# The last chunk's FFN summed in part during its own scans, the rest behind them with four weight places

### What is the reference?

```python
x_dbl = einsum('bld,kd->blk', x, x_proj_w)            # delta_un (128), B (16), C (16)
delta = softplus(einsum('blr,dr->bld', delta_un, dt_proj_w) + dt_proj_b)
state = exp(delta * A) * state + delta * B * x        # along the tokens, 16 states a channel
y = sum over the states of state * C, + x * D_param
x = layernorm(x + y)                                  # over the 2048 channels
out = einsum('bln,nk->blk', x, weight) * scale
v_norm = max(norm(out), EPS)
out = out * (tanh(v_norm) / (v_norm + EPS))
out = out * min(0.99 / max(norm(out), EPS), 1.0)
x = layernorm(x + out)
```

### Which lines change?

The FFN of the first three chunks is as before. For the last chunk each output tile's sum over the input tiles is split. The first 8 to 14 input tiles (those whose `r_b` exists by then; 167 of 256 in all) are summed in steps 72 to 127 of the last chunk's own scans, 3 matmuls a step, evicted by ScalarE as scaled fp32 into buffers that are no longer used (`x_b`, `c_xpw`, `c_dtw`, `u_b`). Behind the last scan the remaining input tiles and the mean term are summed, and VectorE adds the part while it evicts. The remaining weights go to four places (two of them in dead `r_b` slots) instead of two, and the evictions to ten (`g`) instead of two. The transposes of `r_b` to `rT` are issued by step 136, and the mean matmuls of 15 of the 16 tiles are done as their tiles come. The final scaling of the chunk before last moves from ScalarE to GpSimd.

With `P_FFN = 72` and `P_STEP = 3` the numbers of input tiles in the parts (`PART`) are 8, 8, 8, 9, 9, 9, 10, 10, 10, 11, 11, 12, 12, 13, 13, 14.

```diff
+RT_LAST = (119, 119, 120, 120, 121, 121, 123, 123, 125, 125, 127, 127, 128,
+           128, 129, 136)
+S_WR = 100
+P_FFN = 72
+P_STEP = 3
+def partial_tiles():
+    tiles = []
+    for kt in range(NKT):
+        st = P_FFN + sum(tiles) // P_STEP
+        tiles.append(min((st - 16) // NP + 1, NDT - 2))
+    return tiles
+def part_at(st):
+    return min(max(P_STEP * (st - P_FFN), 0), sum(PART))
+def part_done(kt):
+    return P_FFN - (-sum(PART[:kt + 1]) // P_STEP)
+def mean_last(dt):
+    return max(107 + dt, NP * dt + 17)
...
+            if c == LAST and st == S_WR:
+                s.load_w_rest(e, 0)
+                s.load_w_rest(e, 1)
...
-            if c > 0:
+            if 0 < c < NCH:
                 s.sync_tokens(e, c - 1, st)
+            for i in range(NDT):
+                if k == LAST * STEPS + RT_LAST[i]:
+                    s.sync_rt(e, LAST, i)
+            if c == NCH and st == 0:
+                s.load_w_rest(e, 2)
+                s.load_w_rest(e, 3)
+            if c == NCH and st == S_FFN:
+                for kt in range(NKT):
+                    s.sync_et_last(e, kt)
+                    if kt + 4 < NKT:
+                        s.load_w_rest(e, kt + 4)
...
+    def sync_et_last(s, e, kt):
+        S = s.sem
+        n = LAST * NKT + kt
+        e.wait_ge(S["e_ev_v"], kt + 1)
+        if kt == 0:
+            e.wait_ge(S["sq"], LAST * NTB)
+        e.dma_start_transpose(
+            out=s.eT[:, :, kt * 128:(kt + 1) * 128], in_=s.e_last(kt)
+        ).then_inc(S["et1" if n % 2 else "et0"], 16)
...
+    def load_w_rest(s, e, kt):
+        S = s.sem
+        n = PART[kt]
+        if kt < 2:
+            e.wait_ge(S["ffn_mm"], NCH * NKT)
+            e.wait_ge(S["rt_in"], LAST * NDT * 16)
+        elif kt < 4:
+            e.wait_ge(S["part_mm"], NKT - 3 + kt)
+        else:
+            e.wait_ge(S["ffn_mm"], NCH * NKT + kt - 3)
+        e.dma_start(out=s.w_rest(kt)[:, n:NDT, :],
+                    in_=s.wbf_d[kt, :, n:NDT, :]
+                    ).then_inc(S["wr%d" % (kt % 4)], 16)
...
+            hit = r2_at(k, 5)
+            if hit and hit[0] == LAST - 1:
+                s.gpsimd_norm(e, hit[1])
...
+    def gpsimd_norm(s, e, tb):
+        S = s.sem
+        t = s.t
+        col = slice(tb, tb + 1)
+        e.wait_ge(S["nmr"], n_a2(LAST - 1, tb))
+        e.tensor_scalar(s.r2_b[:], s.r2_b[:], t("rq")[:, col],
+                        t("nmr")[:, col], ALU.mult, ALU.add
+                        ).then_inc(S["o_ev_p"], 1)
...
+    def tensor_part(s, e, st):
+        S = s.sem
+        for m in range(part_at(st), part_at(st + 1)):
+            kt = next(q for q in range(NKT) if m < sum(PART[:q + 1]))
+            i = m - sum(PART[:kt])
+            g = NCH * NKT + kt
+            if i == 0:
+                if kt < 2:
+                    e.wait_ge(S["e_ev"], LAST * NKT - 1 + kt)
+                else:
+                    e.wait_ge(S["part_ev"], kt - 1)
+                e.wait_ge(S["w1" if g % 2 else "w0"], (g // 2 + 1) * 16)
+            if i == PART[kt] - 1:
+                e.wait_ge(S["r_ev"], LAST * NDT + i + 1)
+            mm = e.matmul(s.ps_f(kt), s.w_sl[:, g % 2, i, :],
+                          s.r_b[:, (LAST * NDT + i) % NR, :],
+                          start=(i == 0), stop=(i == PART[kt] - 1))
+            if i == PART[kt] - 1:
+                mm.then_inc(S["part_mm"], 1)
...
+    def tensor_rest(s, e):
+        S = s.sem
+        s.ffn_rest(e, 0, PART[0], NDT - 1)
+        s.tensor_mean_last(e, NDT - 1)
+        s.ffn_rest(e, 0, NDT - 1, NDT)
+        s.ffn_rest(e, 1, PART[1], NDT)
+        e.wait_ge(S["mean_ev"], NCH)
+        s.ffn_mean(e, 0)
+        s.ffn_mean(e, 1)
+        s.mrow_mm(e)
+        for kt in range(2, NKT):
+            s.ffn_rest(e, kt, PART[kt], NDT)
+            s.ffn_mean(e, kt)
...
+    def ffn_rest(s, e, kt, first, end):
+        S = s.sem
+        if first == PART[kt]:
+            if kt < 2:
+                e.wait_ge(S["part_ev"], NKT - 1 + kt)
+            else:
+                e.wait_ge(S["e_ev_v"], kt - 1)
+            e.wait_ge(S["wr%d" % (kt % 4)], (kt // 4 + 1) * 16)
+        for dt in range(first, end):
+            e.matmul(s.ps_f(kt), s.w_rest(kt)[:, dt, :],
+                     s.r_b[:, (LAST * NDT + dt) % NR, :],
+                     start=(dt == PART[kt]), stop=False)
...
+            for kt in range(NKT):
+                if k == LAST * STEPS + part_done(kt):
+                    s.scalar_part(e, kt)
...
+    def scalar_part(s, e, kt):
+        S = s.sem
+        e.wait_ge(S["part_mm"], kt + 1)
...
+        e.activation(s.part(kt), s.ps_f(kt), AF.Copy,
+                     scale=s.c_scl[:, kt:kt + 1]).then_inc(S["part_ev"], 1)
...
         for kt in range(NKT):
-            if st == kt_done(kt):
+            if c < LAST and st == kt_done(kt):
...
     def vector_last(s, e, st):
         S = s.sem
         t = s.t
+        if st == S_FFN + 6:
+            for kt in range(NKT):
+                e.wait_ge(S["ffn_mm"], NCH * NKT + kt + 1)
+                e.wait_ge(S["part_ev"], kt + 1)
+                if kt >= 2 * NG:
+                    old = LAST * NKT + kt - 2 * NG
+                    e.wait_ge(S["et1" if old % 2 else "et0"],
+                              (old // 2 + 1) * 16)
+                e.scalar_tensor_tensor(
+                    s.e_last(kt), s.ps_f(kt), s.c_scl[:, kt:kt + 1],
+                    s.part(kt), ALU.mult, ALU.add).then_inc(S["e_ev_v"], 1)
```

More of the change, by code:

```diff
@@ L44 @@
     "cmul", "u_h", "u",
+    "part_mm", "part_ev", "wr0", "wr1", "wr2", "wr3", "e_ev_v", "o_ev_p",
 )
@@ L128, in kt_done @@
     return next(st for st in range(STEPS) if ffn_at(st) >= 17 * (kt + 1))
+def partial_tiles():
[4 more added lines that the diff above has]
+    return tiles
+PART = partial_tiles()
+def part_at(st):
[4 more added lines that the diff above has]
+    return max(107 + dt, NP * dt + 17)
 def tile_u(j):
@@ L234, in r2, with part, part_x, w_rest @@
         return s.r2_late[tb] if c == LAST else s.r2_b[:]
+    def part(s, kt):
+        if kt == 15:
+            return s.u_b[:].rearrange("p s t -> p (s t)").bitcast(F32)
+        if kt in (9, 10):
+            f = s.c_xpw[:].rearrange("p d r -> p (d r)").bitcast(F32)
+            return f[:, (kt - 9) * TL:(kt - 8) * TL]
+        if kt in (12, 13):
+            f = s.c_dtw[:].bitcast(F32)
+            return f[:, (kt - 12) * TL:(kt - 11) * TL]
+        q = s.part_x(kt)
+        return s.x_b[:, q:q + 2, :].rearrange("p s t -> p (s t)").bitcast(F32)
+    def part_x(s, kt):
+        return {0: 16, 1: 18, 2: 20, 3: 22, 4: 0, 5: 2, 6: 4, 7: 6, 8: 8,
+                11: 10, 14: 12}[kt]
+    def w_rest(s, kt):
+        if kt % 4 >= 2:
+            return s.w_sl[:, kt % 2, :, :]
+        q = 12 + 4 * (kt % 4)
+        return s.r_b[:, q:q + 4, :].rearrange("p s (d k) -> p (s d) k", k=128)
+    def e_last(s, kt):
+        return s.g[:, kt % NG, kt // NG % 2, :]
     def t(s, name):
@@ L260, in sync_program @@
             j, p = divmod(k, NP)
-            if c > 0 and st in (2, 3):
+            if 0 < c < NCH and st in (2, 3):
                 s.load_w(e, c * NKT + st - 2)
             for kt in range(2, NKT):
-                if c > 0 and st == kt_done(kt - 2):
+                if 0 < c < NCH and st == kt_done(kt - 2):
                     s.load_w(e, c * NKT + kt)
+            for kt in range(NKT):
+                if c == LAST and st == (part_done(kt - 2) if kt >= 2 else
+                                        kt_done(kt + NKT - 2)):
+                    s.load_w(e, NCH * NKT + kt)
+            if c == LAST and st == S_WR:
+                s.load_w_rest(e, 0)
+                s.load_w_rest(e, 1)
             if k < NK and p - 1 in TP:
@@ L305, in sync_out @@
             e.wait_ge(S["o_ev_v"], tb - 1)
+        elif c == LAST - 1:
+            e.wait_ge(S["o_ev_p"], tb + 1)
         else:
-            e.wait_ge(S["o_ev"], c * NTB + tb + 1)
+            e.wait_ge(S["o_ev"], (c if c < LAST else c - 1) * NTB + tb + 1)
         e.dma_start(out=s.out_d[row:row + 128, :], in_=s.r2(c, tb)
@@ L369, in load_w @@
             e.wait_ge(S["wc%d" % (g % 2)], (g // 2 + 1) * 16)
-        if g >= 2:
+        n = NDT
+        if g >= NCH * NKT:
+            n = PART[g % NKT]
+        if g >= NCH * NKT + 2:
+            e.wait_ge(S["part_mm"], g - NCH * NKT - 1)
+        elif g >= 2:
             e.wait_ge(S["ffn_mm"], g - 1)
-        e.dma_start(out=s.w_sl[:, g % 2, :, :], in_=s.wbf_d[g % NKT]
+        e.dma_start(out=s.w_sl[:, g % 2, 0:n, :],
+                    in_=s.wbf_d[g % NKT, :, 0:n, :]
                     ).then_inc(S["w1" if g % 2 else "w0"], 16)
+    def load_w_rest(s, e, kt):
[11 more added lines that the diff above has]
+                    ).then_inc(S["wr%d" % (kt % 4)], 16)
     def gpsimd_program(s, e):
@@ L386, in gpsimd_program @@
             s.diag_c(e, 0, w)
-        for k in range(NK + S_FFN):
+        for k in range(NK):
             c, st = divmod(k, STEPS)
```

(68 more changed lines are left out.)

### What does the profiler show before the change?

How to read it: one execution, slowest core, us unless ns; L and a number is a source line. 1 busy time by engine, 2 the same in 40 slices (tenths; PEclk the granted TensorE clock), 3 DMA queues, 4 the chain that set the end, 5 groups by cost and what they waited for, 6 DMA issues and landing times.

```text
span 1322.2 us, 26864 instructions; the slowest of 8 cores (1314.5 to 1322.2 us)
## 1 busy us (share of the span) xinstructions
PE 946.2 (72%) x8188; PEld 586.2 (44%) x8336; DVE 1184.8 (90%) x604; ACT 999.9 (76%) x1721; POOL 922.0 (70%) x618
## 2 busy tenths in 40 slices
PE   3566666676699985775788985676799976667870
PEld 0344444454455543443455544444455544444330
DVE  1999999999999999999998999999999999995014
ACT  1567766777777989999776989999677988994154
POOL 2976676768976767889975767889976677884000
PEclk9588887987899998878898998878899998778995
DMA  7499888764589854345589755435688642344943
GB/s 106 97 144 149 129 114 124 122 120 76 121 149 173 175 105 71 83 97 125 109 138 182 160 105 73 82 101 119 109 152 163 149 85 46 87 120 116 204 119 127
DMA packets 334779, 159.58 MB, mean 121 GB/s; under 512 B 310896, under 2 KB 319280, under 8 KB 332336
## 3 DMA queue, kind: packets, MB, share of 16 engines
q1 hardware_dynamic: 325392, 139.90, 52.6%
q0 software_dynamic: 9248, 17.96, 9.9%
HBM read 83.29 MB, written 25.23 MB: 82 GB/s over the span
## 4 chain that ended last, share of the span: by engine, by line
DVE 28%; issue 23%; ACT 22%; PE 8%; SPq 7%; POOL 6%; DMA 5%; ACTq 1%; DVEq 0%; POOLq 0%
DVE h L1123 26%; ACT dae_x L869 11%; ACT dae_x L867 5%; PE pb L773 4%; SPq L362 3%; POOL r_b L564 3%; DMA w_sl<-wbf 2%; DMA uT<-u_b 2%; SPq L317 2%; PE pa L703 1%; POOL g L459 1%; SPq L296 1%; DMA x_b<-xT 1%; ACT r_b L1020 1%; ACT delta L856 1%
## 5 line engine op out<-in xcount | busy, mean ns | idle before, releaser
L1123 DVE TENSOR_TENSOR_SCAN h<-dae_x,state,pa 128x1024 bf16<-128x1024 f32 x384 | 862.2, 2324 | 13.5 <-PE pa L703 11.6
L459 POOL TENSOR_TENSOR g<-h,C_rep 128x1024 bf16<-128x1024 bf16 x320 | 678.0, 2126 | 242.3 <-DVE h L1123 232.2
L703 PE MATMUL pa<-diagB,uT 128*128 128x128 bf16 x4096 | 369.4, 238 | 272.8 <-DVE h L1123 248.7
L867 ACT ACTIVATE dae_x<-delta,c_A 128x512 f32<-128x512 bf16 x512 | 367.2, 717 | 203.7 <-DVE h L1123 202.7
L703 PEld LDWEIGHTS pa<-diagB,uT 128*128 128x128 bf16 x4096 | 281.0, 106 | 462.8 <-issue 450.1
L869 ACT ACTIVATE dae_x<-delta,c_A 128x511 f32<-128x511 bf16 x512 | 361.6, 706 | 0.0
L1123 DVE TENSOR_TENSOR_SCAN h<-dae_x,pa 128x1024 bf16<-128x1024 f32 x128 | 281.2, 2265 | 4.1 <-PE pa L703 3.5
L773 PE MATMUL pb<-r_b,w_sl 128*128 128x512 bf16 x995 | 252.9, 382 | 15.5 <-DMA w_sl<-wbf 13.7
L773 PEld LDWEIGHTS pb<-r_b,w_sl 128*128 128x128 bf16 x1024 | 96.3, 98 | 121.5 <-issue 24.3
L665 PE MATMUL pb<-g,eye_b 128*128 128x512 bf16 x320 | 139.1, 435 | 14.3 <-issue 5.7
L682 PE MATMUL pb<-diagC,hT 128*128 128x128 bf16 x1536 | 135.7, 239 | 0.0
(11 more groups left out here) (127 smaller groups left out, 667.3 us busy)
## 6 DMA issues: line engine op xcount, KB each, us to landing
w_sl<-wbf SPq DMA_DIRECT2D x80, 512.0 KB, 4.1
out<-r_b SPq DMA_DIRECT2D x13, 1024.0 KB, 4.2
x_b<-xT POOLq DMA_DIRECT2D x16, 512.0 KB, 9.1
wbf<-wsw POOLq DMA_DIRECT2D x16, 512.0 KB, 7.0
C_rep<-bcscr SPq DMA_DIRECT2D x20, 256.0 KB, 4.6
hT<-h SPq DMA_TRANSPOSE x192, 3.4
out<-diagB SPq DMA_DIRECT2D x2, 1024.0 KB, 5.1
uT<-u_b SPq DMA_TRANSPOSE x64, 2.8
```

The source lines that it names most:

```text
L459: e.tensor_tensor(s.g[:, g % NG, :, :], s.h[:, p, :, :], s.C_rep[:, GP.index(p), :, :], ALU.mult).then_inc(S["cmul"], 1)
L703: mm = e.matmul(s.ps_b[:, k % 2, n, tb * 128:(tb + 1) * 128], s.uT[:, j % 3, tb, :], s.diagB[:, p, tb, n, :], start=True, stop=True, skip_ ...
L867: e.activation(s.dae_x[:, k % 3, 0, :], s.delta[:, j % 3, :], AF.Exp, scale=s.c_A[:, n:n + 1])
L1123: e.tensor_tensor_scan(s.h[:, p, :, :].rearrange("p n t -> p (n t)"), s.dae_x[:, k % 3, :, :].rearrange("p n t -> p (n t)"), s.ps_b[:, k % ...
```

### What were the times without the change?

| | before |
|---|---|
| time, median of 3 runs | 1328.1 us (1327.4 to 1328.13) |
| profiled execution's own time | 1323.72 us |
| its span (slowest core; cores 1314.5 to 1322.2) | 1322.2 us |
| VectorE busy | 1184.8 us (90%) |
| ScalarE busy | 999.9 us (76%) |
| TensorE busy | 946.2 us (72%) |
| GpSimd busy | 922.0 us (70%) |
| last of the scans' TensorE work ends | 1213.2 us into the span |
| mean granted TensorE clock of the cores | 0.877 to 0.892 |

### What was predicted before the run?

The prediction took the vector engine to bound the scans and, after the last scan, the FFN matmul chain to set the end, with SyncE's queue last after the change: 1328.1 - 35 + 3 = 1296 us, range 1289 to 1307.

### What happened to the run time?

Change in run time: -2.6%.

The changed kernel took 1292.34 us (median of 4 runs, 1290.25 to 1294.0) beside 1327.75 us before (1324.83 to 1328.13). The ratio is 0.9737, with a 95% interval of 0.9717 to 0.9757: 35 us faster. The profiled execution took 1294.0 us and has a span of 1292.4 us on core 0. Runs in which one die was disturbed are left out of the ratios, though not out of the medians.

What follows compares the result with a forecast made beforehand.

Steps and rivals of the forecast that it cites:

- The first step: End after the last scan: 272 FFN matmuls at 226 ns plus weight waits make a 71.6 us chain.
- The second step: End: SyncE's queue then comes last, 16 transposes and 12 weight loads, about 28.5 us; TensorE's work falls 41 us to 24.
- The third step: Start of the end: SyncE's queue can start some 5 us after 1213.2 us, once the first sum is added up.
- The fourth step: Scans: three more matmuls a step fit, ScalarE and GpSimd get tighter; 3 us charged.
- The sum of 35 us in the end, less 3 in the scans: Whole kernel: end 36 us in place of 71.6, a gain of 35, less 3 in the scans: 1296 us.
- The way to a slower kernel: Scans: matmuls at clock 0.81 and evictions delay each of 56 steps over 0.7 us; 40 us lost, about 1333 us.

### Why was the prediction right?

The main cause of the 35 us: the sums of 167 of the last chunk's 256 FFN matmuls were moved from the end, where TensorE set the pace, into the scans, where VectorE does and TensorE was busy 11.6 of 20 us. With all 256 put back behind the last scan and the rest of the change kept, the kernel took 1317.5 us in place of 1292.3: these partial sums (the parts, below) are worth 25 us. Of the other 10 us, about 6 come from the 16 transposes of `r_b`, which now leave SyncE's queue before the end: with these put back too, the ratio to before went from 0.9926 to 0.9971 (1321.3 us). The last 4 us or so belong to what is left: more places for weights and evictions, 15 mean matmuls done ahead, one scaling moved from ScalarE to GpSimd. These were not tested one by one; before, TensorE had waited 4.2 us for weights in the end.

- The first step was that TensorE's FFN work sets the end before, 272 matmuls at 226 ns each with waits for weights, 71.6 us from the first matmul of the token mean to the landing of the last transpose of the FFN's result (`eT`). It held. Without parts the output tiles follow each other every 3.67 us, 17 matmuls at 0.216 us, with no gap, and the time goes up by 25 us.

- The second step was that SyncE's queue comes last in place of TensorE, with 16 transposes and 12 weight loads, some 28.5 us. It held, and it is the step on which the size hung: by the forecast TensorE's work alone fell by 41 us, to 24. From the start of the first `eT` transpose to that of the last the changed kernel takes 27.9 us, in which the queue hardly waits: not at all on four cores, and 3.3 us on the worst. With the 16 transposes of `r_b` back in this queue it was 48.3 us and the kernel 1307.75 us. With the 12 loads issued by ScalarE it was 23.4 us and the kernel 1286.84 us. With 39 matmuls put back on TensorE, 8.4 us of work, the kernel took 1295.3 us, only 3 us more.

- The Trainium skill, "DMA: Bandwidth & Descriptors", in the section "Rules for kernel authors", says that spreading DMAs over several issuing engines gives no bandwidth and saves only the sequencer's issue time. The run with ScalarE's loads agrees: the same bytes, 4.5 us less between the first and the last transpose.

- The third step was the start: the queue can begin with `eT` some 5 us after the scans' last TensorE work, which by the trace of before is 11.7 us after the last scan starts. It was 13.8 us on the mean of the cores, 2 us more than forecast. The transposes of `r_b`, now in the last steps of the scans, stand in the queue before the last `hT` transpose (scan results that TensorE still has to sum) and before the weights of the third and fourth output tile. On core 0 TensorE waited 3.0 us for that `hT`, and 2.8 us for those weights. With the transposes back behind the scans the start came after 10.5 us. So moving them out of the end cost 3.3 us of its start.

- The fourth step was the price in the scans, 3 us. The last scan starts 1.8 us later on the mean of the 8 cores, of one profile each. In two kernels that differ only in the parts (the transposes of `r_b` late in both) it started at 1201.4 us without them and at 1201.5 us with them; with the transposes early, at 1202.2 and 1203.1 us. By these profiles the parts themselves cost about 1 us of scan time or less; the cores of one profile lie about 10 us apart, so a difference of 1 us is not clear of noise.

- The sum of 35 us in the end, less 3 in the scans, gave 1296 us; measured were 36.0 and 1.8 us in the mean of the cores, and 1292.3 us. That the end's 35 came so close is in part luck. The forecast end of 42.7 us after the last scan's start (6.7 to the end of TensorE's scan work, then 36) counts the last transpose's 1.3 us twice, in the queue's 28.5 us and again in the 2.4 us, which run from its issue; it puts the start 2.1 us too early, and has no wait in the queue. With all this it was 1.5 us short of the 44.2 measured. But the end before was also longer than taken: 80.2 us in the mean of the cores, and 78.4 on the one core that was read. Over the whole kernel the cores' spans fell by 33.6 us in the mean, the timed slowest core by 35.4; the fast runs of the changed kernel spread over 3.8 us, and this difference stays unexplained.

- The way to a slower kernel, in which matmuls at the clock of 0.81 and the evictions hold up every scan by 0.7 us, did not come. The clock did not stay at 0.81: from 1120 to 1140 us it was 1.00 with the added matmuls, and VectorE was busy for all 20 us there as before.

- How the parts and the early transposes act together was seen only in the runs. By the ratios, the early transposes alone (no parts) are worth 0.45%, and with the parts 1.25%. The parts are worth 1.1% without the early transposes, and 1.9% with them. Each is worth about 0.8% more beside the other: shortening one of two parallel sides pays until the other sets the end.

### What carries over to other kernels?

When work is taken off the engine that sets a stretch, count next what the DMA issuing queue has to do in it: at 1.2 us for a transpose and 0.5 us for a load, 28 issues are a chain of 27 us with no compute in it. Move issues that do not depend on the stretch out of it, or to an engine that idles there, and expect little from moving more matmuls once an output tile's turn on TensorE (here 9 matmuls, 1.94 us) is down to the queue's turn (1.91 us): beyond that point 39 more, 8.4 us of work, gave about 3 us. Compare the two sides stretch by stretch, with how far the buffers let one run ahead, and not by their totals alone.

### What did the runs show of the hardware that was not expected?

The added matmuls paid part of their own price through the clock. A granted clock of 1.00 is 2.4 GHz; a figure below it is the mean of a window. The windows below are from core 0: before, after, and in the changed kernel without the added matmuls (us; busy time (instructions) of PE, PEld, DVE, ACT and POOL; clock, DMA share, GB/s).

```profile
1100.00:1130.00 30.00, 17.82 (x189) 12.72 (x194) 30.00 (x14) 26.29 (x47) 23.59 (x27) 0.87 0.28 54
...
1160.00:1190.00 30.00, 19.68 (x165) 13.42 (x167) 29.52 (x14) 27.84 (x44) 24.53 (x16) 0.72 0.44 106
```

```profile
1100.00:1130.00 30.00, 23.60 (x224) 13.54 (x223) 30.00 (x15) 28.31 (x52) 22.86 (x22) 1.00 0.47 94
...
1160.00:1190.00 30.00, 26.17 (x241) 15.39 (x239) 29.88 (x14) 28.21 (x46) 29.56 (x19) 1.00 0.60 156
```

```profile
1100.00:1130.00 30.00, 18.58 (x184) 12.39 (x183) 30.00 (x14) 25.87 (x48) 24.02 (x23) 0.83 0.25 48
...
1160.00:1190.00 30.00, 19.53 (x199) 12.28 (x197) 30.00 (x14) 25.10 (x41) 29.52 (x18) 0.94 0.63 132
```

From 1100 to 1130 us the clock rose only with the added matmuls: over the 8 cores it is 0.75 to 0.87 before, 1.00 after, and 0.77 to 0.89 without them. From 1160 to 1190 us it is 0.70 to 0.84 before, 0.94 to 1.00 after, and already 0.83 to 0.98 without them, at about the same busy time of TensorE as before. So in that later stretch a good part of the rise comes from something else in the change, and from what is open.

In the scans from 1070 to 1205 us the scan's input matmuls (`pa<-diagB,uT`) took 246 ns each on core 0 before, 219 ns after, and 240 ns in the kernel without the added matmuls. They fell from 46.2 to 38.8 us of busy time, while 44.0 us of part matmuls came in. Their groups before and after (line, engine, operation, tiles, shape, count, busy us, mean ns, idle us before, by what it was ended):

```profile
L703 PE MATMUL pa<-diagB,uT 128*128 128x128 bf16 x478 | 46.2, 246 | 47.1 <-DVE h L1123 46.7
```

```profile
L933 PE MATMUL pb<-r_b,w_sl 128*128 128x512 bf16 x159 | 44.0, 385 | 1.8 <-DMA w_sl<-wbf 1.8
...
L834 PE MATMUL pa<-diagB,uT 128*128 128x128 bf16 x482 | 38.8, 219 | 21.7 <-DVE h L1352 20.3 <-DMA uT<-u_b 0.7
```

The Trainium skill, "TensorE: Matmul & The Clock Gate", in its Part 1 on the clock gate, says that the throttled state is the default and that activity releases it. The windows from 1100 to 1130 us agree with that: 1.00 with TensorE busy 23.6 of the 30 us, 0.83 and 0.87 with 18.6 and 17.8. Those from 1160 to 1190 us, 0.94 and 0.72 with 19.5 and 19.7 us busy, show that the busy time of a window does not settle it alone.

GpSimd scaled a 128x2048 fp32 block, by a factor and an offset for each partition, in 2.06 us; ScalarE took 2.08 us for the same block before. GpSimd's addition of two bf16 blocks of that shape into fp32 takes 4.07 us.

A load of weights took SyncE's queue 0.52 us to issue between its transposes. In the run in which ScalarE issued the loads, each that it issued one at a time took 0.33 us, and pairs took 0.83 to 2.29 us (cores 0 and 2). That is not ScalarE's merit: before, from 1258 to 1274 us, SyncE's queue took 0.32 to 0.33 us for each of five loads that it issued after a wait.
